# A transformer block on one core: routing of the last rows, eight row buffers and unrolled expert programs

## The chip, the cores and the metric

The kernel runs on 1 core of a Trainium2 chip. The metric is the device time of one execution in microseconds (us). Lower is better. All engines of the core (TensorE for matmuls, VectorE, ScalarE, GpSimd, and SyncE, which starts most DMAs) run programs of their own and meet in semaphores.

## The reference, cut to what matters

Sixteen images become 16 tokens each, 128 text tokens are put behind them, and one transformer block with a mixture of experts follows:

```python
h = tok(x, gamma, beta, W, b)                    # (16, 16, 192): patches, layer norm, projection
h = concatenate([h, txt], axis=1)                # (16, 144, 192), 2304 tokens
h = h + attn(layernorm(h))                       # 12 heads of 16
# ffn, on n = layernorm(h):
probs = softmax(n @ router_w.T)                  # 8 experts
weights, sel = top_k(probs, 2)
h = h + sum over k of weights[:, k] * (gelu(n @ w1[sel[:, k]]) @ w2[sel[:, k]])   # 192 -> 768 -> 192
```

Each token goes to two experts, so there are 4608 routed rows. How many each expert gets is known only when all are routed.

## The kernel before, in words

**Attention and routing.** Eight steps handle two images each. Behind them the attention of the last image, the two tiles of image tokens and three routing groups are finished. A routing group is 256 tokens (two tiles of 128); there are nine, numbered 0 to 8, and 6, 7 and 8 fall behind the last step (`STEPS` is 8). For each, VectorE computes statistics (`post_stats`), GpSimd the power -0.5 (`powers`, line 1657), VectorE the normalised rows (`post_rows`), TensorE turns them (`post_t`, lines 656 to 658) and multiplies them by the router (`post_router`, line 665), VectorE takes the two best experts (`route`, parts 0 to 4), TensorE counts each row's rank in its expert (`post_rank`, lines 673 to 676), VectorE makes row numbers from that (`post_pos`, lines 1362 to 1369). ScalarE computes the exponentials of the softmax (`post_exp`, line 994), and `route` parts 5 to 7 (lines 1349 to 1354) turn them into gates. GpSimd then writes each row twice to a DRAM buffer `routed_rows`, four indirect DMAs per group (`scatter`, line 1745), into a region per expert. `acc16` holds the counts so far; `post_rank` of a group reads it, and `post_pos` adds to it.

**Slots.** The experts' work is cut in 25 slots: slots 0 to 20 have 256 rows of one expert, 21 to 24 have 128. The first five (`EARLY`) are planned from the first six groups alone (`few`), so they can start before all is routed. When all is counted (`pe_cnt`, line 869), VectorE computes a table `itab` of rows and experts of the others. It announces three states by `dv_tab`: 1, the ends of the regions, behind which SyncE writes eight blocks of padding (line 467); 2, slots 5 to 20; 3, the small slots.

Each slot goes through these stages:
- SyncE reads the row number from `itab` and loads the rows into one of 4 buffers `xr` (line 452, or 450 for a small slot). Slot s waits until slot s-4 has been added to the output, since the additions read the token numbers from the same buffer.
- TensorE turns them (`slot_t`, line 796); ScalarE (slots 0 to 4, line 1085) or VectorE (line 1502) copies them out of PSUM.
- TensorE multiplies by `w1` (`up`, line 811, 30 matmuls), ScalarE computes the gelu twice, in two precisions (`gelus`, lines 1078 and 1079), VectorE subtracts them for a low part (`low_g`, line 1494).
- TensorE multiplies by `w2` (`down`, line 826, 36 matmuls, 18 per half); ScalarE (line 1090) or VectorE (line 1512) multiplies by the gate into one of 4 buffers `yb`.
- GpSimd adds the rows to the output by indirect DMAs (`put`, line 1810; two for 256 rows, one for 128). Two slots can add to the same token, so slot s waits until slot s-1's additions have landed.

**What sets the order.** Every engine's program is written out by hand. TensorE's order is `up(s)`, `slot_t(s+1)`, `down(s-1)`. For slots 5 to 20 its program is written out in full, while the other four engines run them in a loop of four turns with four slots each (`Fori`).

## Time and profile before

| | us |
|---|---|
| median of 3 runs | 439.59 (439.43 to 439.77) |
| the profiled execution | 439.98 |
| its span, first to last instruction | 438.0 |
| TensorE busy | 358.1 (82%) |
| VectorE busy | 269.2 (61%) |
| GpSimd busy | 206.6 (47%) |
| ScalarE busy | 204.3 (47%) |
| granted TensorE clock, mean | 0.940 |

The span is cut in 40 slices of about 11 us. One digit is a slice's busy share in tenths:

```profile
PE   0898677798898888888877866769999999999690
DVE  3987546569888888888886938214354454544330
PEclk9959589899999999999999989679999999999996
DMA  8954102422332414141013112841444343443421
```

Slices 21 to 27 (about 225 to 300 us) lie between attention and the even run of the expert slots.

### The profile page before, as it was taken

What the parts mean: (1) busy time and instruction counts of PE and PEld (TensorE: products, weight loads), DVE (VectorE), ACT (ScalarE), POOL (GpSimd) and SP (SyncE); (2) the same over time, 40 slices, a digit from 0 to 9 for tenths busy, and PEclk for the clock granted to TensorE, in tenths of its full rate; (3) what the DMA queues carried; (4) which work ended last, traced back from release to release, by engine and by line L of the source; (5) the groups of instructions that cost most, each with busy time, mean ns of one, the idle gap of its engine ahead of it and who ended that gap; (6) DMA issues with size and microseconds to landing.
All of it is one profiled execution on the core that took longest, in us unless ns stands there. A gap on an engine that the chain in (4) does not pass through costs nothing.

```text
span 438.0 us, 13650 instructions
## 1 busy us (share of the span) xinstructions
PE 358.1 (82%) x4711; PEld 285.1 (65%) x4711; DVE 269.2 (61%) x844; ACT 204.3 (47%) x443; POOL 206.6 (47%) x282
## 2 busy tenths in 40 slices
PE   0898677798898888888877866769999999999690
PEld 0697345466565655655656756549898998989570
DVE  3987546569888888888886938214354454544330
ACT  4415237556565646565624664314445354454230
POOL 4663102816564646565643546522345354453522
PEclk9959589899999999999999989679999999999996
DMA  8954102422332414141013112841444343443421
GB/s 235 247 152 110 52 2 74 129 74 83 103 105 80 119 61 125 55 126 55 0 56 95 46 47 55 192 79 16 66 56 65 53 63 61 57 63 39 56 29 18
DMA packets 29324, 35.04 MB, mean 80 GB/s; under 512 B 3602, under 2 KB 25539, under 8 KB 29283
## 3 DMA queue, kind: packets, MB, share of 16 engines
q1 hardware_dynamic: 20931, 26.32, 21.7%
q0 software_dynamic: 8352, 8.14, 12.9%
q8 instruction: 30, 0.49, 0.5%
q14 instruction: 11, 0.09, 0.1%
HBM read 22.54 MB, written 11.91 MB: 79 GB/s over the span
## 4 chain that ended last, share of the span: by engine, by line
PE 53%; DVE 14%; ACT 10%; DMA 10%; issue 8%; SPq 2%; POOL 2%; POOLq 0%; DVEq 0%; ACTq 0%
PE bank L826 11%; PE bank L811 11%; PE bank L561 6%; DMA out<-xt,area 4%; ACT area L971 4%; PE bank L633 3%; PE bank L635 3%; DMA area<-routed_rows 3%; PE bank L647 3%; PE bank L602 2%; ACT area L954 2%; PE bank L498 2%; PE bank L515 2%; PE bank L796 2%; POOL out L1810 1%
## 5 line engine op out<-in xcount | busy, mean ns | idle before, releaser
L1810 POOL DMA_INDIRECT out<-xt,area x46 | 71.8, 1561 | 93.1 <-DVE xt L1512 61.3
L811 PE MATMUL bank<-area,w1s 128*128 128x256 f16 (+1 forms) x750 | 89.8, 277 | 4.3 <-ACT area L1085 3.5
L811 PEld LDWEIGHTS bank<-area,w1s 128*128 x750 | 72.7, 102 | 17.1 <-issue 5.2
L1078 ACT ACTIVATE area<-bank 128x512 f16<-128x512 f32 (+1 forms) x75 | 42.3, 564 | 88.6 <-PE bank L811 86.6
L826 PE MATMUL bank<-w2s,area 128*128 x828 | 73.3, 246 | 1.6 <-issue 1.0
L1494 DVE TENSOR_TENSOR area<-area 128x512 f16<-128x512 f32 (+1 forms) x75 | 46.0, 643 | 40.7 <-ACT area L1079 40.7
L826 PEld LDWEIGHTS bank<-w2s,area 128*128 128x128 f16 x828 | 65.9, 98 | 5.3 <-issue 2.5
L1745 POOL DMA_INDIRECT routed_rows<-area x36 | 36.7, 1021 | 45.4 <-DVE area L1369 37.1
L561 PE MATMUL bank<-xt,wqk 128*128 (+1 forms) x255 | 43.1, 307 | 1.5 <-DVE xt L1223 0.8
L1079 ACT ACTIVATE area<-bank 128x512 f32<-128x512 f32 (+1 forms) x75 | 41.9, 559 | 0.0
L971 ACT ACTIVATE area<-bank 128x432 f32<-128x432 f32 x64 | 30.6, 539 | 17.8 <-PE bank L602 17.8
L1248 DVE TENSOR_REDUCE area<-bank 128x3 f16<-128x432 f32 x64 | 35.8, 602 | 4.9 <-PE bank L571 4.9
L1730 POOL COPY area<-xt 128x128 f16 (+1 forms) x48 | 13.6, 323 | 40.0 <-PE bank L623 36.2
L561 PEld LDWEIGHTS bank<-xt,wqk 128*128 128x128 f16 x255 | 23.2, 104 | 12.1 <-issue 1.8
L1512 DVE TENSOR_SCALAR xt<-bank,area 128x192 f32<-128x192 f32 x38 | 14.3, 413 | 25.8 <-PE bank L826 25.8
L1754 POOL TENSOR_TENSOR w1s<-stage,w1s 128x768 f32 (+1 forms) x16 | 26.0, 1644 | 4.6 <-ACT w1s L1001 4.6
L647 PE MATMUL bank<-wp,area 128*128 128x192 f32 x108 | 21.4, 336 | 6.1 <-DVE area L1236 6.1
L1657 POOL TENSOR_TENSOR rs<-ve,nhalf 128x2 f32<-128x2 f32 (+1 forms) x13 | 11.5, 882 | 30.7 <-DVE ve L1297 13.9
L1236 DVE SCALAR_TENSOR_TENSOR area<-bank,bq,area 128x288 f16<-128x288 f32 x26 | 13.3, 512 | 20.5 <-ACT area L954 20.5
L633 PE MATMUL bank<-area 128*128 128x144 f32 x96 | 23.7, 329 | 1.2 <-DVE area L1261 1.2
L796 PE MATMUL bank<-id,area 128*128 128x128 f16 x141 | 12.3, 223 | 14.8 <-DMA area<-routed_rows 14.8
L498 PE MATMUL bank<-w2s,area 120*109 120x192 f32 x64 | 15.0, 396 | 10.2 <-ACT area L928 10.2
(242 smaller groups left out, 641.0 us busy)
## 6 DMA issues: line engine op xcount, KB each, us to landing
stage<-a_w SPq DMA_DIRECT2D x16, 384.0 KB, 3.3
area<-routed_rows SPq DMA_DIRECT2D x21, 196.0 KB, 2.4
stage<-a_w SPq DMA_DIRECT2D x16, 192.0 KB, 3.4
w2s<-a_tok_w SPq DMA_DIRECT2D x3, 720.0 KB, 13.8
routed_rows<-area SPq DMA_DIRECT2D x9, 196.0 KB, 4.0
h<-a_txt SPq DMA_DIRECT2D x2, 768.0 KB, 14.9
area<-a_w SPq DMA_DIRECT2D x8, 192.0 KB, 3.4
out<-h SPq DMA_DIRECT2D x8, 192.0 KB
```

The source lines that it names most:

```text
L561: last = mm(bank[first_bank(i, c)][:, 0:2 * S], wqk[:, k, c, :], xt[:, t, cols], start=n == 0, stop=n == 4)
L633: mm(o, vb[u][:, 4 * j:4 * j + 4, :], ptr[u][:, j, :], start=True, stop=True)
L647: last = mm(bank[u][:, 0:D], src(j), wp[:, j, :], start=j == 0, stop=j == HJ - 1)
L811: last = mm(o, w, xe[q][:, t, 0:rows], start=n == 0, stop=n == 4)
L826: last = mm(bank[7][:, D * h:D * h + D], g[q][:, at:at + P], w, start=f == 0 and k == 0 and g is gh, stop=f == FC - 1 and k == 1)
L971: last = actf(pt[u].rearrange("p (j c) t -> p j c t", c=4)[:, :, c, :], by_j(2 + c), ACT.Exp, scale=DH ** -0.5)
L1078: actf(chunks_of(gh[q], b, rows), src, ACT.Gelu_apprx_tanh)
L1079: actf(chunks_of(g32[b], 0, rows), src, ACT.Gelu_apprx_tanh).then_inc(ac_g, 1)
L1248: last = v.tensor_reduce(mmax[u][:, c, 0:HJ], by_j(2 + c), AX, ALU.max)
L1494: v.tensor_tensor(chunks_of(gl[q], b, rows), chunks_of(g32[b], 0, rows), chunks_of(gh[q], b, rows), ALU.subtract).then_inc(dv_gl, 1)
L1745: g.indirect_dma_start(routed[:, :], bass.IndirectOffsetOnAxis(ap=at[:, u, k:k + 1], axis=0), rows[:, u, k, :], None).then_inc(row_st, 16)
L1810: g.indirect_dma_start(out[:, :], bass.IndirectOffsetOnAxis(ap=xr[p][:, h, ROW_ID:ROW_ID + 1].bitcast(U32), axis=0), yb[p][:, h, :], None, ...
```

## The change

1. `xr` has 8 buffers. The four new ones lie in `xt`, which the attention reads until `pe_V` reaches 16. Slot 4's rows are loaded right behind slots 0 to 3, and slot s waits for slot s-8's additions.
2. The exponentials of groups 6, 7 and 8 are computed by GpSimd, as e to the power of the logits (`exponentials`, 128x16 values each). ScalarE loads the gelu table once, at the end of the last attention step; two later table loads and the one in front of slot 0's gelu are gone.
3. The ranks of group 8 count group 7 by two matmuls per tile (`ahead`) in place of waiting for `acc16`, the total is summed from `acc16` and both groups, and both ranks and the total move in front of the second half of `down(0)`. `post_pos` of groups 7 and 8 no longer adds to `acc16`.
4. VectorE makes row numbers and counts before the gates of groups 7 and 8. GpSimd waits for a new `dv_gate` before it writes those rows.
5. TensorE turns and multiplies the last tiles before slot 0's rows, `up(0)` is cut in three, and `down(1)` follows `up(2)`.
6. SyncE reads each table value by itself, and all engines' slot programs are written out in full.

The core of the diff:

```diff
+        xr += [ya[:, 8 * D + 2 * ROW * i:8 * D + 2 * ROW * (i + 1)].rearrange("p (h w) -> p h w", h=2) for i in range(4)]
...
             for s in range(4):
-                slot(s, s, first_slots[s])
+                slot(s)
+
+            sp.wait_ge(pe_V, 2 * STEPS)
+            slot(4)
             sp.wait_ge(dv_h, 2 * STEPS + 2)
             residual_rows(STEPS - 1)
...
-            slot(4, 0, first_slots[4])
             sp.wait_ge(dv_tab, 1)
...
-            with sp.Fori(0, (LARGE - EARLY) // 4) as j:
...
+            for s in range(EARLY, LARGE):
+                slot(s)
...
+                    if ahead:
+                        for a in range(2):
+                            mm(o, ones16[:], ahead.a16[:, a, :], start=False, stop=False)
...
             down(0, 0, es[0], SR, (0,))
             post_rank(STEPS - 1, PV, other)
+            post_rank(STEPS, 0, ending, other)
+
+            all_rows = [acc16] + [r.a16[:, u, :] for r in (other, ending) for u in range(2)]
+            for a, rows in enumerate(all_rows):
+                last = mm(bank[0][0:1, COUNT:COUNT + E], ones16[:, 0:1], rows, start=a == 0, stop=a == len(all_rows) - 1)
+            last.then_inc(pe_cnt, 1)
             down(0, 0, es[0], SR, (1,))
-            slot_t(2, 2)
-            up(2, 0, es[2], SR, (0, 1))
-            pe.wait_ge(dv_pos, STEPS)
-            post_rank(STEPS, 0, ending)
...
+            low_g(1, 1, 0)
...
             post_pos(STEPS - 1, PV, other)
...
+            dve.wait_ge(pe_cnt, 1)
             post_pos(STEPS, 0, ending)
...
+            for part in range(5, 8):
+                r = route(STEPS - 1, part, r, PV, other, rowb_last)
+            for part in range(5, 8):
+                e = route(STEPS, part, e, 0, ending, rowb_end)
...
+            dve.wait_ge(dv_link, e)
+            v.memset(scrap[:, 0:1], 0.0).then_inc(dv_gate, 1)
...
+            def exponentials(i, r=two):
+                pool.wait_ge(dv_l, i + 1)
+                base = euler[:, 0:1].broadcast_to([P, 2 * E])
+                g.tensor_tensor(r.pr.rearrange("p u e -> p (u e)"), base, r.lg.rearrange("p u e -> p (u e)"), ALU.pow).then_inc(po_sm, 1)
...
             scatter(STEPS - 2)
+            exponentials(STEPS - 1, other)
+            exponentials(STEPS, ending)
             pool.wait_ge(h_st, 16 * (STEPS + 3))
...
+            pool.wait_ge(dv_gate, 1)
             scatter(STEPS - 1, rowb_last, other.pos)
             scatter(STEPS, rowb_end, ending.pos)
```

**SyncE, from slot 3's rows to the first padding.** Before, slot 4's rows wait behind two writes of `h` and the first additions (`y_st0`), and everything below waits with them:

```order
L452 DMA area<-routed_rows 128x392
L426 DMA out<-h 128x2x192 [waits dv_h,ld_c]
L463 DMA out<-h 8x16x192 x2
L452 ISA [waits y_st0]
L452 DMA area<-routed_rows 128x392
L442 TENSOR_LOAD itab [waits dv_tab]
L442 ISA x16
L467 ISA
L467 DMA routed_rows<-area 128x392
```

Now:

```order
L459 DMA area<-routed_rows 128x392
L449 TENSOR_LOAD itab [waits pe_V]
L449 ISA x2
L459 ISA
L459 DMA xt<-routed_rows 128x392
L434 DMA out<-h 128x2x192 [waits dv_h,ld_c]
L472 DMA out<-h 8x16x192 x2
L449 TENSOR_LOAD itab [waits dv_tab]
L449 ISA x2
L475 ISA
L475 DMA routed_rows<-area 128x392
```

Slot 4's rows moved in front of the writes of `h` and no longer wait for an addition; each padding has a table read of its own.

**GpSimd, from group 6's rows to the first addition.** Before:

```order
L1745 DMA routed_rows<-area 20736x196 [waits dv_pos,ld_c]
L1745 DMA routed_rows<-area 20736x196 x3
L1745 DMA routed_rows<-area 20736x196 [waits dv_pos,ld_c,h_st]
L1745 DMA routed_rows<-area 20736x196 x3
L1745 DMA routed_rows<-area 20736x196 [waits dv_pos,ld_c]
L1745 DMA routed_rows<-area 20736x196 x3
L1810 DMA out<-xt,area 2560x192 [waits ac_y,ld_c]
```

Now:

```order
L1759 DMA routed_rows<-area 20736x196 [waits dv_pos,ld_c]
L1759 DMA routed_rows<-area 20736x196 x3
L1807 TENSOR_TENSOR area<-euler,area 128x16 [waits dv_l] x2
L1759 DMA routed_rows<-area 20736x196 [waits ld_c,dv_pos,dv_gate,h_st]
L1759 DMA routed_rows<-area 20736x196 x3
L1759 DMA routed_rows<-area 20736x196 [waits dv_pos,ld_c]
L1759 DMA routed_rows<-area 20736x196 x3
L1829 DMA out<-xt,area 2560x192 [waits ac_y,ld_c]
```

Two powers and the wait for the gates stand between group 6's rows and group 7's. A third power stands further up, between the two powers of line 1671.

**VectorE, from group 8's ranks to the table of slots.** Before, group 8's gates (L1349 to L1354) stand in front of its row numbers, and the count follows:

```order
L1349 TENSOR_REDUCE area<-area 128x2 [waits ac_sm,dv_link]
L1351 RECIPROCAL area<-area 128x2 [waits dv_link]
L1354 TENSOR_TENSOR area<-area 128x4 [waits po_row,dv_link]
L1362 TENSOR_TENSOR area<-bank,cst 128x16 [waits pe_K]
L1365 TENSOR_TENSOR area<-area 128x32 [waits dv_place]
L1367 TENSOR_TENSOR area<-area 128x8
L1367 TENSOR_TENSOR area<-area 128x8 [waits dv_link]
L1369 TENSOR_REDUCE area<-area 128x4 [waits dv_link]
L1561 COPY area<-bank 1x8 [waits dv_pos,pe_cnt]
L1562 TENSOR_TENSOR itab<-area,cst 1x8 [waits dv_link]
L1494 TENSOR_TENSOR area<-area 128x512 [waits ac_g] x3
L1566 TENSOR_SCALAR area<-area 1x8
```

Now:

```order
L1369 TENSOR_TENSOR area<-bank,cst 128x16 [waits pe_K,pe_cnt]
L1372 TENSOR_TENSOR area<-area 128x32 [waits dv_place]
L1380 TENSOR_REDUCE area<-area 128x4 [waits dv_link]
L1567 COPY area<-bank 1x8
L1568 TENSOR_TENSOR itab<-area,cst 1x8 [waits dv_link]
L1505 TENSOR_TENSOR area<-area 128x512 [waits ac_g] x2
L1356 TENSOR_REDUCE area<-area 128x2 [waits po_sm,dv_link]
L1358 RECIPROCAL area<-area 128x2 [waits dv_link]
L1361 TENSOR_TENSOR area<-area 128x4 [waits po_row,dv_link]
L1356 TENSOR_REDUCE area<-area 128x2 [waits po_sm,dv_link]
L1358 RECIPROCAL area<-area 128x2 [waits dv_link]
L1361 TENSOR_TENSOR area<-area 128x4 [waits po_row,dv_link]
```

Both groups' gates now stand behind the count and wait for GpSimd (`po_sm`); the table of slots and every later low part of a gelu stand behind them.

## Rows read from the trace of the kernel before

Times are us from the span's start unless marked ns.

**Rows 1.** Busy time by stretch, TensorE's granted clock, DMA share and rate

```profile
238.17:300.83 62.66, 46.60 (x440) 38.99 (x438) 31.64 (x141) 30.16 (x55) 27.94 (x27) 0.86 0.34 78
...
300.00:320.00 20.00, 19.50 (x212) 17.85 (x210) 9.06 (x18) 9.56 (x18) 9.31 (x6) 1.00 0.33 47
```

**Rows 2.** TensorE's timeline, 256 to 304: start, duration, line, count, [idle before]

```profile
256.80 3.65 PE L811 MATMUL bank<-area,w1s 128*128 128x256 f16 x20
...
276.00 0.51 PE L796 MATMUL bank<-id,area 128*128 128x128 f16 x6 [4.33 <-DMA area<-routed_rows]
277.49 6.30 PE L811 MATMUL bank<-area,w1s 128*128 128x256 f16 x30 [0.99 <-ACT area L1085]
...
290.11 0.78 PE L796 MATMUL bank<-id,area 128*128 128x128 f16 x6 [3.35 <-DMA area<-routed_rows]
291.62 6.06 PE L811 MATMUL bank<-area,w1s 128*128 128x256 f16 x30 [0.74 <-DVE area L1502]
...
300.83 3.44 PE L811 MATMUL bank<-area,w1s 128*128 128x256 f16 x30
```

**Rows 3.** TensorE's waits, 238.17 to 300.83: total, times, longest

```profile
PE bank L796 <- DMA area<-routed_rows: 7.7, 2, 4.3
PE bank L811 <- ACT area L1085: 3.5, 3, 1.3
PE bank L673 <- DVE scrap L1346: 2.1, 1, 2.1
```

**Rows 4.** ScalarE's timeline at 253

```profile
253.11 1.28 ACT L1107 ACT_TABLE_LOAD   x1
```

**Rows 5.** VectorE's timeline, count and table of slots

```profile
262.06 0.15 DVE L1561 COPY area<-bank 1x8 f32<-1x8 f32 x1 [4.26 <-PE bank L869]
...
270.10 0.17 DVE L1604 TENSOR_SCALAR itab<-area 1x16 int32<-1x16 f32 x1
```

**Rows 6.** SyncE's queue, from slot 4's rows to slot 5's

```profile
273.56 0.34 SPq L452 DMA_DIRECT2D area<-routed_rows  x1
276.93 5.42 SPq L467 DMA_DIRECT2D routed_rows<-area  x8
287.61 54.61 SPq L452 DMA_DIRECT2D area<-routed_rows  x9
```

**Rows 7.** Chain of waits, a table value read before slot 5's rows

```profile
286.79 0.29 SPq L474
```

**Rows 8.** GpSimd's timeline, scatters and additions

```profile
246.36 1.34 POOL L1745 DMA_INDIRECT routed_rows<-area  x1 [1.03 <-DVE area L1369]
...
256.90 0.95 POOL L1745 DMA_INDIRECT routed_rows<-area  x1 [5.25 <-DVE area L1369]
...
267.89 1.62 POOL L1810 DMA_INDIRECT out<-xt,area  x1 [0.30 <-issue]
...
273.65 1.56 POOL L1810 DMA_INDIRECT out<-xt,area  x1 [2.26 <-DMA out<-xt,area]
```

**Rows 9.** GpSimd's groups by shape, the powers of line 1657

```profile
L1657 POOL TENSOR_TENSOR rs<-ve,nhalf 128x2 f32<-128x2 f32 x11 | 8.1, 739 | 26.1 <-DVE ve L1297 13.9 <-DVE ve L1182 6.6 <-DVE ve L1161 5.6
...
L1657 POOL TENSOR_TENSOR rs<-ve,nhalf 128x8 f32<-128x8 f32 x2 | 3.3, 1666 | 4.6 <-DVE ve L1182 4.6
```

**Rows 10.** The additions' line 1810 by itself, its DMAs to landing

```profile
DMA to landing us min/median/max: 3.4/3.5/6.3
```

**Rows 11.** TensorE's timeline in the small slots

```profile
406.29 0.34 PE L796 MATMUL bank<-id,area 128*128 128x128 f16 x3 [1.38 <-DMA area<-routed_rows]
...
413.94 0.34 PE L796 MATMUL bank<-id,area 128*128 128x128 f16 x3 [2.40 <-DMA area<-routed_rows]
```

**Rows 12.** GpSimd's timeline, three of the last additions

```profile
404.80 1.55 POOL L1810 DMA_INDIRECT out<-xt,area  x1 [3.27 <-DMA out<-xt,area]
...
427.07 1.55 POOL L1810 DMA_INDIRECT out<-xt,area  x1 [3.50 <-DVE xt L1512]
430.90 1.55 POOL L1810 DMA_INDIRECT out<-xt,area  x1 [2.28 <-DMA out<-xt,area]
```

## What was predicted before the run

> **What bounds the kernel now.** I read the busy time by stretch first. From 300 us on TensorE is busy 19.5 of 20 us at full clock: one slot per 6.6 us, bound by TensorE. Between the first slot's `up` at 238.17 and slot 6's at 300.83 it is busy 46.6 of 62.66 us, at a granted clock of 0.86 [rows 1]. So 16.1 us are idle. The timeline shows the rest of the loss: 20 matmuls took 3.65 us, and 30 took 6.30 and 6.06, where 30 take 3.44 at full clock [rows 2]. Against 2.29, 3.44 and 3.44 these are 1.36, 2.86 and 2.62 us; with 0.3 on slow transposes, 7.1 us run at the lower of the two clock levels, each time behind idle stretches of 2 to 5 us. Front loss: 16.1 + 7.1 = 23.2 us.
>
> The waits say what ended the idle time: 7.7 us a DMA of slot rows (slots 4 and 5), 3.5 us ScalarE's copies of turned rows in three pieces, 2.1 us the ranks of group 8, which wait for group 7's row numbers [rows 3]. Behind each stands a chain:
> - Slot 2's copy is followed on ScalarE by a table load, two exponentials and another load [rows 4]; the gates and ranks wait for these.
> - Slot 4's rows are issued at 273.56, once slot 0's additions have landed. The eight paddings stand behind them in SyncE's queue (276.93, 5.42 us of issuing), and slot 5's rows behind those, at 287.61 [rows 6]. VectorE's table for slot 5 was done at 270.3 [rows 5]. So slot 5 is late by a queue, not by its data.
>
> At the end GpSimd bounds. Slots 22 and 23 wait 1.38 and 2.40 us for rows whose buffer is freed by additions [rows 11], and the additions run to 430.90 [rows 12].
>
> **The parts, one by one.**
>
> *Eight buffers, SyncE.* Slots 0 to 3 are issued after a table value each, 0.8 us from reading it (286.79) to the DMA (287.61) [rows 6, 7]. Slot 4's follow at about 234, so TensorE's 4.33 us wait goes. The paddings start when VectorE has the count. Eight at 0.8 + 0.4 us of issuing take 10 us (bounds: 5.42 and 13 us). They hide behind the scatters below, unless they land after them.
>
> *Ranks and count.* I walk TensorE's new order with the durations above. The three last-tile matmuls come before slot 0's turning, so `up(0)` starts near 237.6. It is then cut by the turning of groups 7 and 8, whose rows VectorE finishes near 241.7 and 244.2: two waits of 0.9 us. `up(1)` ends near 249.2 (246.6 before), but both routers are through by then, which cost 1.5 us before. Half of `down(0)`, both ranks and the count end at 252; the count stood at 262.06 [rows 5]. `up(2)` runs unbroken from 253.65 and `up(3)` from 260.4.
>
> *Exponentials on GpSimd.* No row has a power of 128x16. The power of 128x2 took 739 ns, that of 128x8 1666 ns [rows 9]: 155 ns a column, so I take 1666 + 8 x 155 = 2.9 us each (bounds: 0.74 us if flat, 5.8 us if this base costs double). The first delays `powers` of group 8 by some 1.5 us, which VectorE's row work covers. The other two stand behind group 6's four scatters (246.36 on, 5.3 us [rows 8]), 251.7 to 257.5. Without the 2.6 us of table loads ScalarE is no longer late. But VectorE now waits for these powers, and behind it stand the table and `low_g(2)`: gates at 258.2; the table's first half 4.1 us; low parts of slot 2 at 262.3 to 264.2; table done at 266.3. `down(2)` needs those low parts at 264.0, so at 2.9 us a power they are just in time, and slot 4's copy costs TensorE about 0.3 us.
>
> *Scatters and slot 5.* The gate at 258.2 plus 0.8 us, the distance in the trace from VectorE's row numbers to the DMA at 256.90, starts eight scatters at 259.0. They took 256.90 to 267.89 = 11.0 us [rows 8], so the first addition starts at 270.0, 2.1 us later than before. The last rows land near 271.2, the table value is read 0.8 us later, and the load takes 2.5 us as at 287.61 to 290.11 [rows 2, 6]: slot 5's rows are there at 274.5. TensorE has ended `down(3)` at 273.8. It waits 0.7, then 0.8 for VectorE's copy [rows 2], then runs one `up` slower by at most the 1.36 us of the row at 256.80.
>
> Remaining front loss: 0.9 + 0.9 + 0.3 + 0.7 + 0.8 + 1.3, and 1.3 for small waits I can't place (before, those under 2 us that no term here names came to about that): 6.2 us. **Front gain: 23.2 - 6.2 = 17.0 us**, so slot 6's `up` at 283.8.
>
> *Additions.* They start at 270.0 while slots run ahead. The row distance of two additions of large slots that only waited for each other is 273.65 - 267.89 = 5.76 us [rows 8]. At that pace slot 19's addition could start at 270.0 + 19 x 5.76 = 379.4; TensorE allows 404.80 - 17.0 = 387.8 [rows 12]. So TensorE still bounds, and the bound changes sides at 6.2 us a slot.
>
> *The end.* With rows loaded early, TensorE no longer waits in slots 22 and 23, and GpSimd is bound by itself from slot 19's addition on: two large slots at 5.8, three small ones at 430.90 - 427.07 = 3.83. I take 23.4 us where 430.90 - 404.80 = 26.1 were [rows 12]. **End gain: 2.7 us.**
>
> *Unrolled programs.* Zero: in the even run the four looped engines wait for TensorE, which is busy 19.5 of 20 us [rows 1]. At most the 0.5 us in 20 goes, 2.5 us over 100. The Trainium skill, Runtime: NRT & Kernel Launch, Instruction fetch mechanics, says that a taken branch out of the fetched window stalls the engine and that unrolling is preferred for that. By it the looped engines would speed up; since they wait anyway, the sum would be at most those 2.5 us better, 417.4.
>
> **Sum.** 439.98 - 17.0 - 2.7 = 420.3 for a profiled execution. The profiled one stood 0.39 above the median, so 419.9; I say 420.0.
>
> **The rivals.**
> 1. *The additions become the chain.* GpSimd's DMAs took 3.4 to 6.3 us to land, median 3.5 [rows 10]. With loads and paddings running beside the first ones, the pace may be 6.5 to 6.9. At 6.7 slot 19's starts at 397.3, 9.5 us behind TensorE: 429.5. For it: the long landings exist. Against: half of them are within 0.1 us of the least. The Trainium skill, DMA: Bandwidth & Descriptors, Queues, rings and completion order, says that a DMA engine goes round the queues with work, packet by packet. By that rule paddings and scatters lengthen each other while both run, 259 to 265. The trace agrees once: while the paddings ran the page shows its highest DMA share behind attention, and one addition took 6.3 us to land [rows 10].
> 2. *Powers cost other than I take.* Flat at 0.74 us: the gates come 4.3 us earlier, slot 5 never waits and its `up` runs at full clock, 2.8 us better, 417. Double at 5.8 us: gates, scatters and slot 2's low parts 5.8 us later, straight onto TensorE: 426, and the additions start at 276.
> 3. *Slower than before.* The additions' pace of all slots goes over 7.2 us: 270.0 + 19 x 7.2 = 406.8, past 404.80, then 23.4 + 9.1 to the end and outside the span: 441.3. It decides from 7.1 us on. It needs a mean landing near 4.8 us where the median is 3.5.
> 4. *The wait for slot 5 stays.* Paddings that land after 280, since each reads its value alone and shares the engines with eight scatters, would keep half of the front gain's last term: 428. For it: 5.42 us of issuing took until 286.6 to land, 9.7 us from its first [rows 6]. Against: it starts near 253 instead of 277.
>
> **Chances.** Forecast 0.60 (own range 416.5 to 424). Rival 1 0.14, rival 2 0.12 (half each way), rival 4 0.05, rival 3 0.05, and 0.04 for a smaller effect near or past no change by something unseen. The range 415.5 to 429 leaves out rival 3 and the worse part of rivals 1 and 4. A measurement here tells about 0.2% from no change. Faster 0.91, same 0.02, slower 0.07.
>
> **What would show it.** Right: slot 4's rows issued before the writes of `h`; the count's copy on VectorE near 252; two powers of about 2.9 us on GpSimd between scatters, ending near 257.5; the first addition near 270; slot 5 turned near 274.5; no `up` of 6 us; slot 6's `up` near 284; additions 5.8 us apart until some slot near 14 and 6.6 after. Wrong: additions over 6.2 us apart throughout, TensorE waiting for `low_g(2)` or for slot 5 by more than 2 us, or several `up` at the lower clock.

## The result: 414.7 us, and where the 25 us came from

The changed kernel takes 414.7 us (median of 4 runs, 411.1 to 416.3) where the kernel before took 439.5 beside it: a ratio of 0.9442, 95% interval 0.9363 to 0.9520. Run again later it gave 414.25 and 0.9448 (0.9395 to 0.9501). The profiled execution took 414.41 us with a span of 412.4, at a mean granted clock of 0.960. The forecast was 420.0, its range 415.5 to 429: the direction was right and most of the chain too, but the gain was 5 us larger than forecast, and the median lies 0.8 us past the range's low end.

The same slices of the page as before, of the changed kernel (TensorE's busy tenths and the clock):

```profile
PE   0896579798888888888888789979999999999980
...
PEclk9999668969999999999999999999999999999995
```

The dip in the middle has gone. The stretch from slot 0's `up` (236.81) to slot 6's (281.15), and an even stretch, answer to [rows 1] (columns as there):

```profile
236.81:281.15 44.34, 39.73 (x452) 35.33 (x453) 30.67 (x135) 26.36 (x50) 31.45 (x26) 1.00 0.35 99
300.00:320.00 20.00, 20.00 (x222) 18.98 (x221) 9.58 (x18) 9.77 (x18) 11.62 (x8) 1.00 0.45 72
```

The stretch took 44.3 us where 62.7 were, at a clock of 1.00 instead of 0.86, and TensorE is idle 4.6 us in it, where 16.1 were. In the even run TensorE is busy 20.00 of 20 us, before 19.50. Its timeline (start, duration, line, count, [idle before]) against [rows 2]:

```profile
236.81 1.26 PE L821 MATMUL bank<-area,w1s 128*128 128x256 f16 x10 [0.86 <-ACT area L1097]
...
260.80 0.50 PE L806 MATMUL bank<-id,xt 128*128 128x128 f16 x6
...
265.12 3.53 PE L821 MATMUL bank<-area,w1s 128*128 128x256 f16 x30 [0.51 <-ACT area L1097]
...
273.32 0.51 PE L806 MATMUL bank<-id,xt 128*128 128x128 f16 x6 [1.59 <-DMA xt<-routed_rows]
274.57 3.45 PE L821 MATMUL bank<-area,w1s 128*128 128x256 f16 x30 [0.74 <-DVE area L1513]
...
281.15 3.44 PE L821 MATMUL bank<-area,w1s 128*128 128x256 f16 x30
...
379.69 1.95 PE L821 MATMUL bank<-area,w1s 128*128 128x128 f16 x30
381.58 0.33 PE L806 MATMUL bank<-id,xt 128*128 128x128 f16 x3
```

Slot 4 is turned at 260.80 with no wait (4.33 us before), slot 5 after 1.59 us (3.35 before), and every `up` of 30 takes 3.44 to 3.53 us. The turning at 381.58, slot 22's, no longer waits, against 1.38 in [rows 11]. TensorE's waits up to slot 6 answer to [rows 3] (of the 1.4 us for ScalarE, 0.86 end at 236.81 and lie ahead of the stretch):

```profile
PE bank L662 <- DVE area L1318: 1.7, 2, 0.9
PE bank L806 <- DMA xt<-routed_rows: 1.6, 1, 1.6
PE bank L821 <- ACT area L1097: 1.4, 2, 0.9
PE bank L821 <- DVE area L1513: 0.7, 1, 0.7
```

With 439.98 − 414.41 = 25.6 us between the two profiled executions, and 438.0 − 412.4 = 25.6 between their spans, the gain divides at two instants of TensorE's timeline, slot 6's `up` and slot 21's (300.83 and 403.00 before, 281.15 and 379.69 after):

| stretch | before | after | gain | forecast |
|---|---|---|---|---|
| start to slot 6's `up` | 300.83 | 281.15 | 19.7 | 17.0 |
| slot 6's `up` to slot 21's | 102.17 | 98.54 | 3.6 | 0 |
| slot 21's `up` to the end | 35.0 | 32.7 | 2.3 | 2.7 |

One caution goes with all that follows. What comes ahead of slot 0's `up` is hardly touched by the change, yet it took 238.17 us before, 236.81 after, and between 232.5 and 238.5 in the profiles of the experiments, 233.87 in a second profile of this very kernel. So stretches are compared from slot 0's `up` (T0), where the second profile repeats the first closely (of the kernel before there is one profile):

| from T0, us | to slot 6's `up` | to slot 21's `up` | to the end |
|---|---|---|---|
| before | 62.66 | 164.83 | 199.8 |
| after | 44.34 | 142.88 | 175.6 |
| after, second profile | 44.22 | 142.75 | 175.8 |

Of the 25.6 us 1.4 are a T0 that lay earlier; 24.2 are behind it.

The other engines, against [rows 5, 6 and 8]. GpSimd's timeline of the changed kernel:

```profile
236.94 2.89 POOL L1807 TENSOR_TENSOR area<-euler,area 128x16 f32<-128x16 f32 x1 [1.57 <-DVE area L1343]
...
249.86 5.87 POOL L1807 TENSOR_TENSOR area<-euler,area 128x16 f32<-128x16 f32 x2
257.30 1.04 POOL L1759 DMA_INDIRECT routed_rows<-area  x1 [1.57 <-issue]
...
268.66 2.61 POOL L1829 DMA_INDIRECT out<-xt,area  x1 [0.30 <-issue]
...
276.87 1.56 POOL L1829 DMA_INDIRECT out<-xt,area  x1 [3.71 <-DMA out<-xt,area]
...
382.12 1.55 POOL L1829 DMA_INDIRECT out<-xt,area  x1 [2.10 <-DMA out<-xt,area]
```

VectorE's copy of the counts, and its two waits for the powers:

```profile
250.19 0.14 DVE L1567 COPY area<-bank 1x8 f32<-1x8 f32 x1
...
252.96 0.17 DVE L1356 TENSOR_REDUCE area<-area 128x2 f32<-128x16 f32 x1 [1.23 <-POOL area L1807]
...
255.83 0.17 DVE L1356 TENSOR_REDUCE area<-area 128x2 f32<-128x16 f32 x1 [2.29 <-POOL area L1807]
```

SyncE's queue:

```profile
233.85 0.33 SPq L459 DMA_DIRECT2D xt<-routed_rows  x1
...
251.48 8.84 SPq L475 DMA_DIRECT2D routed_rows<-area  x8
270.53 2.57 SPq L459 DMA_DIRECT2D xt<-routed_rows  x3
```

Slot 4's rows are issued at 233.85, 40 us sooner than the 273.56 of [rows 6]; the paddings at 251.48 and not at 276.93; slot 5's rows, the first of the three at 270.53, no longer stand behind them in time.

### The profile page after: what moved, and what is told of

It is laid out like the page before. It is cut to its first block and busy times, and to the rows that moved or that the text cites. A ratio compares the mean times of both kernels' runs of the same rounds, so it can differ in the third digit from the quotient of the medians.

```text
span 412.4 us, 13450 instructions
## 1 busy us (share of the span) xinstructions
PE 348.3 (84%) x4716; PEld 281.2 (68%) x4716; DVE 268.1 (65%) x841; ACT 202.3 (49%) x438; POOL 218.1 (53%) x286
## 5 line engine op out<-in xcount | busy, mean ns | idle before, releaser
L821 PE MATMUL bank<-area,w1s 128*128 128x256 f16 (+1 forms) x750 | 83.5, 265 | 2.1 <-ACT area L1097 1.4
L821 PEld LDWEIGHTS bank<-area,w1s 128*128 x750 | 69.0, 98 | 11.6 <-issue 2.7
L1505 DVE TENSOR_TENSOR area<-area 128x512 f16<-128x512 f32 (+1 forms) x75 | 46.2, 643 | 29.7 <-ACT area L1091 29.6
L1829 POOL DMA_INDIRECT out<-xt,area x25 | 40.3, 1613 | 33.8 <-DMA out<-xt,area 20.8
L1829 POOL DMA_INDIRECT out<-xt x21 | 34.0, 1619 | 30.3 <-DMA out<-xt 20.7
L982 ACT ACTIVATE area<-bank 128x432 f32<-128x432 f32 x64 | 30.5, 538 | 19.5 <-PE bank L608 19.5
L653 PEld LDWEIGHTS bank<-wp,area 128*128 128x128 f32 x108 | 17.5, 194 | 7.7 <-DVE area L1240 6.5
L965 ACT ACTIVATE area<-bank,bqlo,cst 128x288 f16<-128x288 f32 x26 | 15.7, 607 | 13.5 <-PE bank L567 13.5
```

The costliest lines, as they stand in the source:

```text
L653: last = mm(bank[u][:, 0:D], src(j), wp[:, j, :], start=j == 0, stop=j == HJ - 1)
L821: last = mm(o, w, xe[q][:, t, 0:rows], start=n == 0, stop=n == 4)
L982: last = actf(pt[u].rearrange("p (j c) t -> p j c t", c=4)[:, :, c, :], by_j(2 + c), ACT.Exp, scale=DH ** -0.5)
L1505: v.tensor_tensor(chunks_of(gl[q], b, rows), chunks_of(g32[b], 0, rows), chunks_of(gh[q], b, rows), ALU.subtract).then_inc(dv_gl, 1)
L1829: g.indirect_dma_start(out[:, :], bass.IndirectOffsetOnAxis(ap=xr[s % 8][:, h, ROW_ID:ROW_ID + 1].bitcast(U32), axis=0), yb[s % 4][:, h, : ...
```

## The experiments

Eleven runs, each profiled and timed in three or more rounds beside the kernel before: nine kernels, one of them twice, and the changed kernel once more. They were timed in three groups on three chips, so medians are best compared by their ratios to the kernel before of the same group.

### Slot 4's load back behind the first additions

```diff
-            sp.wait_ge(pe_V, 2 * STEPS)
-            slot(4)
             ... (writes of h)
+            sp.wait_ge(y_st[0], added(0))
+            slot(4)
```

> The changed kernel, with slot 4's rows loaded where they were before: behind the writes of h and behind the landing of slot 0's additions, in front of the paddings. Theory A (SyncE's queue was the front loss, and all other front edits are hidden without this one): slot 4's rows come near 275, the paddings start near 275 and take 9 to 10 us, slot 5's rows near 288 to 290; TensorE's slot 6 starts near 296 to 299 instead of 281; 14 to 18 us slower than the changed kernel, 427 to 432. Theory B (the front gain came from ranks, count and table loads, and slot 4 is a small part): at most 6 us slower.

Measured: 430.06 us, ratio 0.9829 (0.9796 to 0.9862). Its TensorE timeline and its SyncE queue:

```profile
272.99 0.82 PE L806 MATMUL bank<-id,xt 128*128 128x128 f16 x6 [16.27 <-DMA xt<-routed_rows]
...
286.55 0.82 PE L806 MATMUL bank<-id,xt 128*128 128x128 f16 x6 [2.38 <-DMA xt<-routed_rows]
288.11 5.87 PE L821 MATMUL bank<-area,w1s 128*128 128x256 f16 x30 [0.74 <-DVE area L1513]
```

```profile
271.81 9.16 SPq L475 DMA_DIRECT2D routed_rows<-area  x8
283.58 2.62 SPq L459 DMA_DIRECT2D xt<-routed_rows  x3
```

One wait moved, and it drags the paddings (271.81, 251.48 in the changed kernel), slot 5 (2.38 us late) and an `up` mostly at the lower clock (5.87 us at a granted clock of 0.57) behind it: 64.6 us from T0 to slot 6's `up`, 20.2 more than in the changed kernel, and 20.2 more to the end (195.8 for 175.6). The two ratios, 0.9829 and 0.9442, make it some 17 us of the time. Theory A foresaw it. Note that the wait is longer here than it was before the change (4.33 us), because TensorE reaches it earlier (`up(3)` starts 20.7 us behind T0, 27.1 before) and the first addition lands no sooner (its start is 31.8 us behind T0, 29.7 before).

### The other way round: only slot 4 gets a buffer

The kernel before, with a fifth buffer in `xt` that slot 4 alone uses, loaded behind slot 3's, and VectorE's slot program written out.

```diff
+        xr.append(ya[:, 8 * D:8 * D + 2 * ROW].rearrange("p (h w) -> p h w", h=2))
...
+            sp.wait_ge(pe_V, 2 * STEPS)
+            slot(4, 4, first_slots[4])
...
-            slot(4, 0, first_slots[4])
```

> The kernel before, with only a fifth row buffer, used by slot 4, whose rows are loaded right behind slot 3's (VectorE's slot loop is written out for this; nothing else changed). Theory A: slot 4's wait of 4.3 us goes, the paddings start near 265, slot 5's rows are held by slot 1's additions until about 279 and turned near 281.5 instead of 290.1, the up matmuls of slots 4 and 5 run at full clock or nearly; 8 to 13 us faster than before, 427 to 431. Theory B (ranks, count and table loads carry the gain): within 4 us of before.

Measured: 430.17 us, ratio 0.9878 (0.9831 to 0.9925). On the medians that is 1.2%; the distance from T0 to the end fell by 8.1 us (199.8 to 191.7), of which 7.7 up to slot 6's `up` (55.0 for 62.7). Slot 4 is turned at 268.96 with no wait, but in front of it TensorE still waits for ScalarE (1.27 us twice), and slot 5's rows are still late (TensorE waits 2.48 us for them at 279.80). SyncE's queue no longer holds them: the paddings are issued by 267.6 and the load goes out at 277.57, when the second addition of slot 1 (273.91, 3.50 us to landing) frees the buffer, as the expectation had it:

```profile
262.87 4.71 SPq L469 DMA_DIRECT2D routed_rows<-area  x8
277.57 19.60 SPq L453 DMA_DIRECT2D area<-routed_rows  x4
```

So the parts of the front gain need each other: the early load of slot 4 alone brings 7.7 of the 18.3 us up to slot 6's `up`, and the rest of the change without it brings nothing there (64.6 against 62.7). The third part is the buffers of the slots behind slot 4, which the next runs take away.

### How many buffers: four, five, six

Everything unrolled and early as in the changed kernel, but the rows of slot 6 and later wait for the additions of the slot N before, N = 4, 5, 6 where the changed kernel has 8.

```diff
-                if s >= 8:
-                    sp.wait_ge(y_st[s % 4], added(s - 8))
+                if s > EARLY:
+                    sp.wait_ge(y_st[(s - N) % 4], added(s - N))
```

> The changed kernel, with one wait put back: the rows of slot s (from slot 6 on) are loaded only when slot s-4's additions have landed, as with four buffers, instead of slot s-8's. Theory A (the even run gained because rows that arrive just in time kept TensorE's sequencer from running ahead, so reads of the expert table and late rows cost it): TensorE's way from slot 6's to slot 21's up grows from 98.5 us by 3 to 8 us, small gaps come back in front of the down matmuls, and slots 22 and 23 wait for rows again; 3 to 7 us slower than the changed kernel. Theory B (the even run gained from the unrolled programs of the other engines): way and time stay within 1 us of the changed kernel, except at most 2 us in the last four slots.

> The changed kernel, but the rows of slot 6 and later are loaded only after the additions of the slot five before have landed (eight before in the changed kernel, four before in the kernel with four buffers). Theory A, the additions begin late and then run at a pace a little quicker than TensorE's, so a buffer short costs one wait at slot 6 and little behind it: with four buffers that wait was 11.16 us, and the additions of two slots stand some 5.8 us apart, so it is 5.4 us here, with 1.3 us for the lower clock behind it: slot 6's up projection 51.0 us after slot 0's (44.3 in the changed kernel, 57.5 with four), slots 6 to 21 in 98.5 to 100 us, the run about 7 to 8 us above the changed kernel's, 421 to 423. Theory B, fewer buffers cost in the even run whatever happens ahead of it: slots 6 to 21 stay at 101 to 102 us as with four.

> The same with six: the rows of slot s wait for the additions of slot s - 6. Theory A: slot 0's additions have landed just when slot 6's rows are wanted, so a wait of 0 to 1.7 us at slot 6 and none behind it; slots 6 to 21 in 98.5 to 99 us; the run 0 to 2 us above the changed kernel's. Theory B: the buffers cover small delays all along and the even run is slower by 1 us or more: 6 to 21 in over 99.5 us.

| buffers | median, ratio (interval) | wait at slot 6 | T0 to slot 6's `up` | slot 6's to 21's | T0 to the end |
|---|---|---|---|---|---|
| 4 | 430.3, 0.9853 (0.9804 to 0.9901) | 11.16 | 57.5 | 101.7 | 193.7 |
| 5 | 421.5, 0.9579 (0.9494 to 0.9664) | 5.67 | 51.9 | 98.5 | 183.5 |
| 6 | 414.8, 0.9436 (0.9359 to 0.9514) | none | 44.2 | 98.5 | 175.6 |
| 8 | 414.7, 0.9442 (0.9363 to 0.9520) | none | 44.3 | 98.5 | 175.6 |

The wait in TensorE's timeline with four buffers, and behind it that with five:

```profile
287.81 0.82 PE L806 MATMUL bank<-id,xt 128*128 128x128 f16 x6 [11.16 <-DMA xt<-routed_rows]
```

```profile
283.18 0.82 PE L806 MATMUL bank<-id,xt 128*128 128x128 f16 x6 [5.67 <-DMA xt<-routed_rows]
283.79 4.68 PE L836 MATMUL bank<-w2s,area 128*128 x36
288.31 3.44 PE L821 MATMUL bank<-area,w1s 128*128 128x256 f16 x30
```

The late start of the additions is what more buffers pay for: each one taken away below six costs about one distance of two slots' additions (waits of 5.67 and 11.16 us, so 5.5 more for the second), and the `down` behind the wait costs 1.6 us more (4.68 for 3.13, at a granted clock of 0.64). The expectation for four buffers had 3 to 7 us over the changed kernel and missed this wait: from T0 to the end it is 18.1 us.

This changes how the front gain reads. With four buffers all the early work together, slot 4's load included, reaches slot 6's `up` 57.5 us behind T0, only 5.2 us sooner than the kernel before, and later than the 55.0 of the run where slot 4 alone got a buffer. (Slot 6 is turned only 0.6 us later than there, but the `down` behind the long wait takes 4.75 us for 3.13.) The other 13.2 of the 18.3 us need the fifth and the sixth buffer as well.

The even run loses only when there are no more than four: 101.7 us unrolled against 102.17 in loops before the change, both with four, and 98.5 with five, six or eight. TensorE is idle 1.6 us in the 101.7 and busy 100.1, nearly as before the change (2.0 and 100.2). So of the 3.6 us that slots 6 to 21 gained, 3.2 stand with the buffers and some 0.5 with the unrolling. Theory B of the run with five, that fewer than eight cost in the even run, is out from five buffers on. What was not tried is loops with eight buffers, so the 0.5 is a difference and not a run.

### The powers of GpSimd: none, double, or tanh on ScalarE

First the exponentials of groups 6, 7 and 8 back on ScalarE with their three table loads, everything else as changed:

```diff
+            post_exp(STEPS - 2)
+            nc.scalar.preload_act_table(ACT.Gelu_apprx_tanh)
...
+            nc.scalar.preload_act_table(ACT.Exp)
+            post_exp(STEPS - 1, other)
+            post_exp(STEPS, ending)
+            nc.scalar.preload_act_table(ACT.Gelu_apprx_tanh)
...
-            exponentials(STEPS - 2)
-            exponentials(STEPS - 1, other)
-            exponentials(STEPS, ending)
```

> The changed kernel, with the exponentials of groups 6, 7 and 8 on ScalarE again, with its three table loads (the first in front of slot 1's copy, the others behind slot 2's copy), and none on GpSimd. Theory A (two powers of 2.9 us on GpSimd stand in the chain to the scatters, a table load does not hurt while ScalarE has slack): gates ready near 253 instead of 256.4, scatters and first addition 2 to 3 us earlier, time 0 to 3 us below the changed kernel. Theory B (the table loads were a main part of the front loss): slot 2's and slot 1's gelus come 2.6 us late, TensorE waits again in slots 1 to 3, time 1 to 4 us above the changed kernel.

Then the powers of groups 7 and 8 done twice, the first time into a spare tile:

```diff
+                if i > STEPS - 2:
+                    g.tensor_tensor(spare[:, i - STEPS + 1, :], base, r.lg.rearrange("p u e -> p (u e)"), ALU.pow)
```

> The changed kernel, with GpSimd's powers of groups 7 and 8 each computed twice (the first result goes to a spare tile). Measured from slot 0's up, since the attention in front varies by 4 us between executions. Theory A (the powers stand in the chain gates, scatters, slot 5's rows, and in the additions' chain): the first scatter and the first addition come 5.8 us later, slot 5's wait grows from 1.6 to about 7 us, the end comes 4 to 6 us later. Theory B (they are covered, and the gain of the ScalarE version came from elsewhere): under 1.5 us later.

And a third way: t = tanh(x/2) by ScalarE, and (1 + t)/(1 − t), which is e to the x, by four small instructions of VectorE; the gates then stand ahead of slot 1's and 2's low parts.

```diff
+            post_exp(STEPS - 2, two, ACT.Tanh, 0.5)
...
+                        v.tensor_scalar(r.hit[:, :, 0, :], r.pr, 1.0, None, ALU.add)
+                        link(v.tensor_scalar(r.hit[:, :, 1, :], r.pr, -1.0, 1.0, ALU.mult, ALU.add))
+                        link(v.reciprocal(r.hit[:, :, 1, :], r.hit[:, :, 1, :]))
+                        link(v.tensor_tensor(r.pr, r.hit[:, :, 0, :], r.hit[:, :, 1, :], ALU.mult))
```

> The changed kernel without powers and without table loads for them: ScalarE computes t = tanh(x/2), which needs no other table than the gelu, and VectorE (1+t)/(1-t) in four small operations, in front of the low parts of slot 1. If the gates bound the scatters, they come near 252 to 253 instead of 256.4, the first addition near 264 to 265 (with slot 0's up at 236.8), slot 5 is not waited for, and from slot 0's up to the end 3.5 to 5 us go against the changed kernel and 0 to 1.5 us against the version with the exponentials on ScalarE (172.2 us). If TensorE's order is all that bounds, no more than 1 us against the changed kernel.

The first was run a second time, since it looked like the best kernel of all:

> The changed kernel with the exponentials of groups 7, 8 and of slot 0's group left on ScalarE with their table loads, once more. Theory: GpSimd's two powers of 2.9 us stand in front of its last eight scatters, and those in front of the first additions; without them slot 0's up to the end takes 172 us against 175.6 to 175.8, so the time is 3 us below the changed kernel's, a ratio to the kernel before near 0.94 on this chip. Rival, the first run was a fast start of the program and no more: the distance from slot 0's up to the end is again 175 us or more.

| exponentials | median, ratio (interval) | T0 to first addition | to slot 6's `up` | to the end |
|---|---|---|---|---|
| GpSimd (changed kernel) | 414.7, 0.9442 (0.9363 to 0.9520) | 31.9 | 44.3 | 175.6 |
| GpSimd, twice | 418.9, 0.9555 (0.9499 to 0.9610) | 37.5 | 50.0 | 181.3 |
| ScalarE, three table loads | 410.7, 0.9397 (0.9343 to 0.9451) | 27.4 | 41.3 | 172.2 |
| the same again | 409.5, 0.9298 (0.9223 to 0.9372) | 27.4 | 41.3 | 172.2 |
| ScalarE's tanh, VectorE | 413.5, 0.9389 (0.9339 to 0.9439) | 29.4 | 42.1 | 173.7 |

The run with doubled powers shows how a power reaches TensorE: VectorE waits in its order for the gates' exponentials, and the low parts of slot 2's gelu, which `down(2)` needs, stand behind them (VectorE's timeline, then TensorE's):

```profile
254.51 0.17 DVE L1357 TENSOR_REDUCE area<-area 128x2 f32<-128x16 f32 x1 [4.10 <-POOL area L1810]
...
260.23 0.17 DVE L1357 TENSOR_REDUCE area<-area 128x2 f32<-128x16 f32 x1 [5.14 <-POOL area L1810]
...
264.74 1.90 DVE L1506 TENSOR_TENSOR area<-area 128x512 f16<-128x512 f32 x3
```

```profile
265.68 5.78 PE L837 MATMUL bank<-w2s,area 128*128 x36 [5.70 <-DVE area L1506]
```

Two more powers of 2.9 us made slot 6's `up` and the end 5.7 us later, one for one. The expectation had the size right and the path wrong: TensorE does not wait 7 us for slot 5's rows, it does not wait for them at all; it waits these 5.70 us for the low parts, and the `down` behind runs in 5.78 us at a granted clock of 0.51. Taking the powers away gave back 3.0 and 3.4. With the exponentials on ScalarE, TensorE and GpSimd meet this (ScalarE's timeline, then GpSimd's):

```profile
248.22 1.28 ACT L1116 ACT_TABLE_LOAD   x1
249.51 0.32 ACT L1005 ACTIVATE area<-area 128x16 f32<-128x16 f32 x2
249.85 1.28 ACT L1119 ACT_TABLE_LOAD   x1
```

```profile
252.79 0.96 POOL L1761 DMA_INDIRECT routed_rows<-area  x1 [3.74 <-DVE scrap L1580]
...
263.48 1.62 POOL L1828 DMA_INDIRECT out<-xt,area  x1 [0.31 <-issue]
```

Two loads and two exponentials take ScalarE 2.9 us, on an engine with nothing urgent at 248.22, and TensorE has no wait for ScalarE behind them; two powers take GpSimd 5.87 us just ahead of its last eight scatters. The last eight scatters begin 16.7 us behind T0 instead of 20.5. So this part of the change, taken by itself, loses about 3.4 us. That rests on the distances from T0, 172.2 us in both profiles against 175.6 and 175.8, as the second run's theory had it. The medians of 410.7 and 409.5 are the lowest of the study, but the first ratio, 0.9397, can't be told from the changed kernel's 0.9442 or from the 0.9389 of the tanh version, and the interval of the second, 0.9298, only just touches the changed kernel's.

The tanh version has no table load at all behind the attention, but from T0 to the end it takes 1.5 us longer, and gains 1.9 us where 3.5 to 5 were expected: its first scatter starts 8.7 us behind T0 against 7.9, since four more instructions stand in VectorE's order ahead of it, and its first addition comes 2.0 us later than with exponentials on ScalarE. The Trainium skill, ScalarE: Activation LUTs, Table sets: the hidden batching unit, lists tanh with exp and with sigmoid, and counts about 2.7 us for one load. The same page splits that, under What ACT_TABLE_LOAD costs, into 1.28 us for the load and 1.38 us for a drain. The traces agree with the load, 1.28 us each, and show no drain: in the rows above the exponentials start 0.01 us behind a load. In the tanh version the gelus of the slots stand before and behind the tanhs at 251.29, and the only load of the stretch is at 228.66. So the set that this gelu uses holds tanh too, which the list neither shows nor rules out.

### The ranks one after the other

Group 8's ranks wait for group 7's row numbers again, instead of counting group 7 by two more matmuls per tile, and stand with the total behind the second half of `down(0)`.

```diff
             post_rank(STEPS - 1, PV, other)
-            post_rank(STEPS, 0, ending, other)
+            down(0, 0, es[0], SR, (1,))
+            pe.wait_ge(dv_pos, STEPS)
+            post_rank(STEPS, 0, ending)
```

> The changed kernel, with group 8's ranks waiting for group 7's row numbers and its addition to acc16 again, behind all of slot 0's down, in place of counting group 7 by matmuls. Theory A (the two powers on GpSimd end at 255.7 and hide it): the count comes 2 us later, TensorE waits 1 to 1.5 us once, gates and scatters stay; 0 to 1.5 us later in all. Theory B (the order of ranks was a main part of the front gain): 2.5 us or more later.

Measured: 415.4 us, ratio 0.9442 (0.9395 to 0.9489); 176.3 us from T0 to the end against 175.6. `down(0)`'s second half stands where the wait would be, and TensorE's timeline has no wait there: `down(0)`'s half runs at 249.19, the total of the counts at 250.87, `up(2)` at 251.02.

The total is ready 13.8 us behind T0 instead of 12.4, slot 5's wait is 1.82 us where 1.59 were, and its `up` ran partly at the lower clock (4.84 for 3.45, at a granted clock of 0.70), so slot 6's `up` is 1.4 us later; 0.7 of it is left at the end. What ended the 2.1 us wait of [rows 3] is the place of the ranks in the order. The way of counting is worth 0.7 us in one profile, and nothing that the medians can tell.

### The changed kernel once more

> The changed kernel once more, for the spread of its own times and for the distances from slot 0's up: slot 6's up 44.3 us behind it, slot 21's 142.9, the end of the span 175.6, each within 0.5 us; the time itself within 411 to 417, by when slot 0's up comes.

Measured: 414.25 us, ratio 0.9448 (0.9395 to 0.9501). Its profile has T0 at 233.87 and repeats every distance behind it within 0.2 us, as the table in the section on the result shows.

## Where the prediction was right, and which of its steps failed

**Right, by its own steps.**
- Slot 4's wait goes: from 4.33 us to none. The forecast saw 0.3 us for slot 4's copy; it was 0.51.
- The count on VectorE near 252: at 250.19, that is 13.4 us behind T0, where the walk through TensorE's order had 14.4.
- A power of 128x16 at 2.9 us: 2.89, and 5.87 for two. Both bounds, 0.74 and 5.8, were far off; two smaller shapes of the same instruction and a straight line through them gave it [rows 9].
- Powers ending near 257.5: at 255.7. First addition near 270: at 268.66. VectorE's table at 266.3: at 264.30. Less the 0.8 us by which T0 lay earlier than assumed, each is 0.5 to 1.2 us early: the powers start behind group 6's scatters, at 249.86 where 251.7 was taken, and the others stand behind the powers.
- Slot 5 turned near 274.5: at 273.32, after 1.59 us where 0.7 were forecast, followed by the forecast 0.8 of VectorE's copy (0.74).
- The two waits for the turning of groups 7 and 8, "two waits of 0.9 us": 0.90 and 0.80.
- Rival 4, slot 5 late by its queue, and rival 2, the price of the powers, did not come. Rival 3 neither; its own sum is 2.0 us too high (406.8 + 23.4 + 9.1 is 439.3 and not 441.3, since the 9.1 already hold what lies outside the span), so at 7.2 us a slot it would have been no change, not slower.

**Wrong 1: the even run, "Zero: in the even run the four looped engines wait for TensorE".** Slots 6 to 21 gained 3.6 us, 3.6% of that stretch. The step had the 19.5 busy of 20 us in hand [rows 1], allowed "at most" 2.5 us for it and forecast none of that. It credited the eight buffers only in the front and at the end. The runs with four and five buffers show that four are just too few for the even run too, by 3.2 us, and five are enough: with four, the load of slot s waits for the additions of slot s-4, and in that stretch of the kernel before TensorE waited twice for such rows (0.34 and 0.62 us). Idle time of 0.5 in 20 us was not the whole of it: over slots 6 to 21 TensorE was idle 2.0 us before, and busy 100.2 us where the changed kernel has 98.5 in all. What a late row costs shows partly as longer matmuls (in the kernel before a `down` of 3.19 to 3.24 us behind a short wait, 3.13 without), so idle time alone undercounts it. Why these matmuls are longer was not tried.

**Wrong 2: the remaining front loss, 6.2 us.** It was 4.6 idle and next to nothing at the lower clock. Two terms were put in and did not come: 1.3 us for an `up` at the lower clock behind slot 5 (it took 3.45), and 1.3 us "for small waits I can't place". Against them slot 5's wait was 0.9 us longer. A further 1.4 us are no gain of the change but T0's place in this execution. 17.0 + 1.3 + 1.3 − 0.9 + 1.4 is 20.1, the measured 19.7 within half a microsecond. The mechanism was right here and the sizes were off. But the forecast named the buffers in the front only for slot 4's wait; the runs show that without the fifth and sixth buffer 13.2 us of it are not there.

**The end, 2.7 us: the gain was 2.3** from slot 21's `up` and 2.9 from slot 19's addition (30.3 us to the span's end for 33.2). The additions from slot 19 on run by themselves, as forecast, 23.0 us from 382.12 to 405.16 where 23.4 were taken. The step in front of them was wrong. The forecast had TensorE bound slot 19's addition (387.8 against 379.4 for GpSimd), so that the additions would catch up near slot 14. They catch up nowhere. VectorE's products of slots 14 and 19, and GpSimd's additions of slots 13 and 14:

```profile
347.15 0.74 DVE L1523 TENSOR_SCALAR xt<-bank,xt 128x192 f32<-128x192 f32 x2 [1.21 <-PE bank L836]
...
379.89 0.74 DVE L1523 TENSOR_SCALAR xt<-bank,area 128x192 f32<-128x192 f32 x2 [1.33 <-PE bank L836]
```

```profile
346.34 1.55 POOL L1829 DMA_INDIRECT out<-xt  x1 [2.29 <-DMA out<-xt]
...
352.03 1.92 POOL L1829 DMA_INDIRECT out<-xt  x1 [2.29 <-DMA out<-xt]
```

Slot 14's product is there at 347.9 and its addition starts at 352.03, released by the landing of the one before. The product of slot 19 is there at 380.6; its addition starts at 382.12, still later, and waits for the landing of slot 18's. GpSimd's waits from 270 us on say the same of the changed kernel:

```profile
POOL out L1829 <- DMA out<-xt,area: 27.7, 11, 3.7
POOL out L1829 <- DMA out<-xt: 27.4, 12, 2.5
...
POOL out L1829 <- DVE xt L1523: 2.6, 2, 2.3
```

Of the last row 2.3 us stand before slot 11's addition at 334.99, 7 us behind that slot's own product, so that was a landing too. With the exponentials on ScalarE, where the additions start 4.4 us earlier, they do catch up, from slot 16 on:

```profile
POOL out L1828 <- DVE xt L1525: 12.5, 5, 3.2
```

So rival 1's mechanism, "the additions become the chain", is what the changed kernel has, at a pace of (382.12 − 268.66)/19 = 5.97 us where 5.76 were taken and 6.2 would have been the limit on the forecast's own working: rival 1 right in kind and wrong in size. Of the 4.0 us that 5.76 a slot falls short by, 3.7 are two gaps, 8.21 us behind slot 0's addition and 6.96 behind slot 16's. The two engines are nearly level, with TensorE 3.6 us faster than assumed. So the end of the changed kernel follows from the start of the first addition, and TensorE's 3.6 us in the even run are worth less at the end than in the table above: had they not come, slot 19's product would be there at 384.2, 2.1 us behind 382.12, so an estimate of 2.1 us at the end. And 4.4 us less in front of the first addition gave 3.4 and not 4.4 at the end, because from slot 16 on TensorE bounds again.

**What the range missed.** The range's low end, 415.5, was rival 2's faster half (417) with little beyond it. The 2.5 us that the even run could give at most, and the 2.6 us of the two terms that did not come, point the same way, and neither was taken off the low end. Together they put it at 414.9, close to the measured 414.7. The 1.4 us by which T0 lay earlier in the profiled execution are chance: the other profiles put it from 4.3 us earlier to 1.7 us later than this one.

## What to carry over

Where one queue serves several needs, a load that waits for a buffer holds back everything behind it: price the whole queue, and ask how many buffers the lag between first use and release takes. Here six were enough, and each one below that cost about the distance of two releases. Up to slot 6's `up` all parts together brought 18 us, the early load alone 7.7, everything without the early load nothing, and everything with four buffers 5. And test a bundle of edits part by part even when it wins: one part of this one, the exponentials moved to GpSimd to spare ScalarE two table loads, cost 3.4 us, because the scatters, the first additions and slot 2's low parts all stood behind GpSimd's powers.

## What the runs showed that I had not expected

- The stretch ahead of the first slot took from 232.5 to 238.5 us in 13 profiles, and 2.9 us apart for one and the same kernel (236.81 and 233.87), while what lies behind it repeated within 0.2 us. So two single spans here can differ by some 3 us for nothing, and in the two kernels profiled twice the distances from a common instant repeated within 0.2.
- The first addition of all took GpSimd 2.61 us where others take 1.55. It did so in all six profiles of the changed kernel with nothing edited but the buffers or the ranks, and 1.61 or 1.62 in the other seven, so it hangs on what runs beside it. What that is was not tried.
- Slot 0's landing held the next addition back by 3.71 us where later ones wait 2.2. With eight buffers, where the loads of slots 5, 6 and 7 are issued together (at 270.53), that wait was 2.9 to 3.7 us in seven profiles; in the runs with four, five and six it was 2.2 to 2.3. The end came 175.6 us behind T0 with six as with eight all the same.
- The same wait, slot 4's rows behind the first additions, was 4.33 us long in the kernel before and 16.27 us in the changed one: the size of a wait belongs to the order around it.
